# Sorted pair shares of an attention and mixture-of-experts layer: 4 KB load pieces by choice and whole stores, in place of 2 KB halves

### What does this kernel compute?

```python
def reference(x, w_qkv, w_out, w_router, b_router, w_inter, w_exp_out):
    x = x + attn(layernorm(x), w_qkv, w_out)          # linear attention, 16 heads
    h = layernorm(x)
    w = softmax(h @ w_router.T + b_router)            # 8192 x 8
    top_vals, top_idx = top_k(w, 2)                   # two choices of each token
    # each expert takes up to capacity = 1280 of the tokens that chose it
    hmid = relu(einsum('ceh,ehi->cei', taken, w_inter))
    out = einsum('cei,eih->ceh', hmid, w_exp_out) * weights
    return x + zeros.at[used_tokens].add(out)         # 8 x 1024 x 128
```

### What was edited?

Turns 1 to 5 were loaded as two halves of four tokens a partition, each with both choices: a piece of 2 KB for each choice and partition. Turn 6 was loaded whole, both choices together. Now turns 1 to 6 are each loaded by choice: one load of 512 KB for the first choice and one for the second, in pieces of 4 KB a partition. VectorE adds the residual to the first choice once the first load is in, then waits for the second load and adds it. The sums of turns 1 to 6 are made over 8 tokens at once (128x1024), and stored whole, 4 KB a partition. Turns 0 and 7 stay as they were.

```diff
-    HALVES = [(r, t, t + HALF) for r in range(1, NB - 2) for t in (0, HALF)]
-    ENDS = [(NB - 2, 0, TILES), (NB - 1, 0, HALF), (NB - 1, HALF, TILES)]
-    PIECES = QUARTERS + HALVES + ENDS
-    LOADS = [(0, 0, TILES)] + HALVES + ENDS
-    LOAD_OF = [0] * FIRST_SUMS + [1 + k for k in range(len(LOADS) - 1)]
+    ENDS = [(NB - 1, 0, HALF), (NB - 1, HALF, TILES)]
+    PIECES = QUARTERS + [(r, 0, TILES) for r in range(1, NB - 1)] + ENDS
+    LOADS = [(0, 0, TOP, 0, TILES)] + [(r, k, k + 1, 0, TILES) for r in range(1, NB - 1) for k in range(TOP)] + [
+        (r, 0, TOP, lo, hi) for r, lo, hi in ENDS]
+    LOADS_OF = [(0, 0)] * FIRST_SUMS + [(1 + 2 * r, 2 + 2 * r) for r in range(NB - 2)] + [
+        (len(LOADS) - 2, len(LOADS) - 2), (len(LOADS) - 1, len(LOADS) - 1)]
     STORES = [(0, t, t + HALF, FIRST_SUMS) for t in (0, HALF)] + [
-        (r, lo, hi, FIRST_SUMS + 1 + k) for k, (r, lo, hi) in enumerate(HALVES + ENDS)]
+        (r, lo, hi, FIRST_SUMS + 1 + k) for k, (r, lo, hi) in enumerate(PIECES[FIRST_SUMS:])]
...
             def load_pairs(n):
-                r, lo, hi = LOADS[n]
-                if r == EARLY and lo == 0:
+                r, k_lo, k_hi, lo, hi = LOADS[n]
+                if r == EARLY and k_lo == 0:
                     sp.wait_ge(h_made, CHUNKS * 2)
-                if lo == 0:
+                if lo == 0 and k_lo == 0:
                     for k in range(TURNS):
                         sp.wait_ge(shared[k], landings[r][k])
-                sp.dma_start(pair(r)[:, :, lo:hi], shares_v[numbers[r]][:, :, lo:hi]).then_inc(pair_in[n], ON_QUEUE)
+                sp.dma_start(pair(r)[:, k_lo:k_hi, lo:hi], shares_v[numbers[r]][:, k_lo:k_hi, lo:hi]).then_inc(pair_in[n], ON_QUEUE)
...
             def add_shares(n):
                 r, lo, hi = PIECES[n]
-                dve.wait_ge(pair_in[LOAD_OF[n]], ON_QUEUE)
+                dve.wait_ge(pair_in[LOADS_OF[n][0]], ON_QUEUE)
                 total_x = pair(r)[:, 0, lo:hi]
                 v.tensor_tensor(total_x, xs[:, sum_numbers[r], lo:hi, 0:D], total_x, ALU.add).then_inc(pair_summed, 1)
                 dve.wait_ge(pair_summed, n + 1)
+                dve.wait_ge(pair_in[LOADS_OF[n][1]], ON_QUEUE)
                 v.tensor_tensor(total_x, total_x, pair(r)[:, 1, lo:hi], ALU.add).then_inc(out_ready, 1)
```

### What does the profiler show before the change?

The page is one execution under the profiler, slowest core; times in us unless marked ns, Lnnn a source line. Parts: engine busy times, 40 slices in busy tenths (PEclk is TensorE's granted clock), DMA queues, the critical chain, the costliest instruction groups (busy, mean ns, idle before and its releaser), DMA issues.

```text
span 334.8 us, 7628 instructions
## 1 busy us (share of the span) xinstructions
PE 285.7 (85%) x2237; PEld 252.8 (76%) x2237; DVE 275.5 (82%) x1083; ACT 163.5 (49%) x361; POOL 211.4 (63%) x231
## 2 busy tenths in 40 slices
PE   3989999999999999989699999999999999992000
PEld 3668597878787878856379999999999999992000
DVE  6998998989898989899996887676777778967754
ACT  2564657465665656533235565656465655540000
POOL 5200177677777777777777777777777777777000
PEclk9999999999999999999989999999999999997555
DMA  6789999952112121200241212232323463139898
GB/s 185 219 288 418 363 410 410 388 169 87 50 47 74 46 73 36 65 25 27 60 104 43 65 43 71 84 98 77 92 90 104 124 221 102 49 100 399 230 411 342
DMA packets 34889, 52.64 MB, mean 157 GB/s; under 512 B 5462, under 2 KB 23990, under 8 KB 33568
## 3 DMA queue, kind: packets, MB, share of 16 engines
q1 hardware_dynamic: 26032, 37.24, 33.1%
q0 software_dynamic: 6656, 10.72, 9.7%
q10 hardware_dynamic: 2160, 4.20, 3.2%
HBM read 22.95 MB, written 33.16 MB: 168 GB/s over the span
## 4 chain that ended last, share of the span: by engine, by line
PE 42%; DVE 38%; DMA 7%; issue 6%; ACT 3%; POOL 1%; SPq 1%; ACTq 0%; DVEq 0%; POOLq 0%
PE bank L822 33%; DMA pair_late<-shares 4%; DVE stats L1178 4%; DVE xs L1175 3%; PE bank L830 3%; DVE on L1166 2%; PE bank L864 2%; DVE top_idx L1204 2%; DVE w_lo L1322 2%; DVE rnrm L1161 2%; DVE stats L1086 2%; DVE phik L1126 2%; DVE phiqt L1132 2%; DVE top_val L1199 1%; POOL shares L559 1%
## 5 line engine op out<-in xcount | busy, mean ns | idle before, releaser
L545 POOL DMA_INDIRECT places<-xs,spot x128 | 126.5, 989 | 67.4 <-issue 65.3
L559 POOL DMA_INDIRECT shares<-yo,row_tokens x80 | 78.3, 979 | 24.8 <-issue 19.3
L1483 DVE SCALAR_TENSOR_TENSOR hid_lo<-bank,hid_hi 128x512 fp32r<-128x512 f32 x80 | 55.0, 691 | 15.5 <-ACT hid_hi L1032 13.6
L1032 ACT ACTIVATE hid_hi<-bank 128x512 fp32r<-128x512 f32 x80 | 47.6, 598 | 17.7 <-PE bank L822 13.0
L822 PE MATMUL bank<-rt_hi,w_hi 128*128 128x256 f32 x160 | 48.6, 304 | 0.0
L822 PE MATMUL bank<-hid_hi,w_hi 128*128 128x256 f32 x160 | 48.5, 303 | 0.0
L822 PE MATMUL bank<-rt_lo,w_hi 128*128 128x256 f32 x160 | 45.3, 283 | 0.0
L822 PE MATMUL bank<-rt_hi,w_lo 128*128 128x256 f32 x160 | 45.2, 283 | 0.0
L822 PE MATMUL bank<-hid_lo,w_hi 128*128 128x256 f32 x160 | 45.2, 282 | 0.0
L822 PE MATMUL bank<-hid_hi,w_lo 128*128 128x256 f32 x160 | 45.1, 282 | 0.0
L1039 ACT COPY yt<-bank 128x256 f32<-128x256 f32 x40 | 14.9, 372 | 42.5 <-PE bank L822 42.5
(11 more groups left out here) (178 smaller groups left out, 644.4 us busy)
## 6 DMA issues: line engine op xcount, KB each, us to landing
shares<-zeros SPq DMA_DIRECT2D x8, 1024.0 KB
places<-empty SPq DMA_DIRECT2D x8, 720.0 KB, 9.2
rows<-places SPq DMA_DIRECT2D x40, 144.0 KB, 2.1
xs<-in_L_attn_x_dram SPq DMA_DIRECT2D x7, 512.0 KB, 4.9
pair_early<-shares SPq DMA_DIRECT2D x6, 512.0 KB, 8.1
pair_late<-shares SPq DMA_DIRECT2D x6, 512.0 KB, 8.5
w<-n_L_ffn_experts_out_dram SPq DMA_DIRECT2D x8, 256.0 KB, 5.3
w<-L_ffn_experts_inter_dram SPq DMA_DIRECT2D x8, 256.0 KB, 6.0
```

What stands on the lines that cost most here:

```text
L545: g.indirect_dma_start(out=places, out_offset=bass.IndirectOffsetOnAxis(ap=spot[:, b.n, k, t:t + 1], axis=0), in_=xs[:, b.n, t, :], in_off ...
L559: g.indirect_dma_start(out=shares, out_offset=bass.IndirectOffsetOnAxis(ap=row_tokens[:, c % KEPT, k:k + 1], axis=0), in_=yo[:, c % KEPT, ...
L1032: f(hid_hl[0][:, v, 2 * h:2 * h + 2, :].rearrange("p i n -> p (i n)"), bank[2 + 2 * v + h][:], ACT.Relu).then_inc(h_hi_ready, 1)
L1483: v.scalar_tensor_tensor(out=lo, in0=bank[2 + 2 * w + h][:], scalar=0.0, in1=hi.bitcast(F32), op0=ALU.max, op1=ALU.subtract).then_inc(h_lo ...
```

### How long did it take before?

| what | us |
|---|---|
| median of 3 runs (lowest, highest) | 338.07 (336.04, 338.79) |
| the profiled execution's own time | 336.52 |
| its span in the profile | 334.8 |
| VectorE busy in the span | 275.5 (82%) |
| TensorE matmul busy | 285.7 (85%) |
| GpSimd busy | 211.4 (63%) |
| ScalarE busy | 163.5 (49%) |

### Did it help?

The edit cost 0.61% of the run time.

The changed kernel takes 339.65 us (median of 35 runs, 337.35 to 341.17) against 337.54 us before (35 runs, 335.05 to 339.45): a ratio of 1.0061, interval 1.0044 to 1.0077, so 2.1 us slower. The forecast was 336.6 us. The profiled execution took 337.58 us with a span of 335.9 us. That is 2 us less than the median, so this one trace shows how the work runs, and not the whole loss.

A forecast was written before the change was run, and what follows sets the result against it. Memory traffic was taken to bound the end: savings of 0.5 and 1.0 us, less 0.1 for turn 6, made about 1.4 us. Taking 1.5 from the 338.07 us median gave 336.6 us, range 334.0 to 338.8.

The forecast's parts named there:

- only the speed of all traffic behind 310 us counts: Kernel's end: DMA engines' speed moving pairs and sums behind 310 us sets the time; about 1.4 us gain.
- The saving of 3.5 ns for each 2 KB packet: Behind 310 us, loads of turns 4 and 5 and stores of turns 1 to 5: 0.5 us saved over 16 engines.
- The dear start of a burst as a cost of each packet: Loads from 310 to 318 us: 32 ns more for each of 1024 packets comes down by half, 1.0 us saved.
- The way to the other side: At the end: later whole stores pile up behind loads, turn 6 loses 8 KB packets; costs 1 us, 339.1 us.
- Fewer and larger sums lie off the chain: VectorE's sums behind 310 us: fewer, larger sums gain nothing, as VectorE waits for loads there; no size given.

### Why was the prediction wrong?

**The main cause.** The change made the stores of turns 1 to 5 4 KB a partition, twice the size of before, while loads that the end waits for still ran. The DMA engines move the packets of two full queues in about equal numbers, and a packet here is one piece, so larger store pieces take bytes from the loads. From 318 to 326 us the loads had 2.27 of 3.29 MB before and 1.63 of 3.24 MB in the first trace of the changed kernel (446 packets against 441 of the stores). In a second trace of it the loads of turn 7, in pieces of 2 KB, had only a third: 0.58 of 1.66 MB in 4 us, in 289 packets against 294. With the stores of turns 1 to 5 alone put back to 2 KB pieces, and loads and sums left as the change has them, the loads had 2.06 of 3.24 MB from 318 to 326, and the kernel took 337.68 us, ratio 1.0000 to before (0.9973 to 1.0028); the changed kernel took 339.65 us and, repeated, 340.22 us. So the loss of 2.1 us hangs on the stores' being whole; the interval leaves some 0.9 us of it, at most, to something else.

The Trainium skill has a rule of this kind in "DMA: Bandwidth & Descriptors", section "Queues, rings and completion order": each DMA engine goes round its queues and switches at packet boundaries, and a packet there is a group of descriptors. By that rule, the trace agrees in the counts: 294 against 289 packets, and 419 against 419 with the stores put back. The packets that the traces count here are single pieces of 2, 4 or 8 KB, beside a few of 4 bytes.

**The step that failed: that only the speed of all traffic behind 310 us counts.** Memory traffic does set the end. But the forecast counted how much the engines move, and put at nothing how they are shared between the loads that the end waits for and the stores that it doesn't wait for. In the second trace of the changed kernel they moved 1.66 MB from 324 to 328, 2% more than the 1.63 before, so the bytes did go a little faster. But the order was worse. Stores put off fill the engines while the last half is summed; stores done early leave them empty then. Ahead of the last store the engines moved less than 150 GB/s for 2.5 us in that trace, for 1.5 us in the first one and for 1.2 us with the stores put back to 2 KB; before there was no such gap. The forecast was 1.5 us down, and the measured change is 2.1 us up. (The three runs that it started from had a median of 338.07 us, and 35 runs have 337.54, so 0.5 us of the distance between forecast and time goes the other way.)

**The saving of 3.5 ns for each 2 KB packet, 0.5 us: near enough.** Store packets of 4 KB took 65.5% of 64 us for 294, 143 ns; two of 2 KB had taken 2 x 76 ns (56.6% of 64 us for 478), so 4.5 ns were saved for each. With the loads by choice alone the kernel took 336.52 us, ratio 0.9991 (0.996 to 1.0021). The interval allows such a gain and doesn't prove it.

**The dear start of a burst as a cost of each packet, 1.0 us: wrong as well.** The forecast took it that the time by which load packets were dearer from 310 to 318 us would halve with their number. It goes with the bytes. From 310 to 318 us loads cost 113 ns for 1.9 KB before (59 ns a KB) and 206 ns for 3.7 KB after (56 ns a KB). This term was two thirds of the forecast gain.

**The way to the other side, 339.1 us: near in size, wrong in its working.** The forecast had the stores pile up behind the loads, and the last store share the engines with them. It was the reverse. The stores went through ahead of the last loads, and the last store had the engines to itself, late. That 339.1 lies near the measured 339.65 is luck.

**Fewer and larger sums lie off the chain: not contradicted.** A stretched scatter, GpSimd's sending of expert results to memory, was beside them in the traces of the changed kernel (1.96 us in place of 0.97). It was also in the trace of the kernel that stored only turns 1 to 3 whole, which took 337.38 us, ratio 0.9994. And the kernel with the stores put back to 2 KB kept the long sums at no loss. One small thing did lie on the chain: the change had VectorE wait twice for the same load of turn 7, and in its second trace the last sum started 0.49 us behind the last landing, in place of 0.13 us before and with that wait left out. Without it the kernel took 339.84 us, against 340.22 with it, too close to tell what it costs.

**What stays open.** Whole stores in part of the turns cost nothing: with turns 1 to 3 alone 337.38 us, with turns 4 and 5 alone 336.77 us (ratio 0.9973, 0.9952 to 0.9994), both with all loads by choice. One reading is that the last loads then met 2 KB stores for much of their time. In the first of these the trace had 361 load and 358 store packets from 324 to 328, of 0.70 and 0.93 MB. A second is that a late last load costs only once the store queue has run dry. Both fit, and neither was tested apart. Against the first stands that with turns 4 and 5 alone whole the last load took 15.9 us to land, the longest of all traces.

Whole stores without loads by choice gave 338.17 us, ratio 1.0017 (0.9987 to 1.0047), though the turn 7 loads had the same third of the bytes there (0.58 of 1.66 MB) and the engines the same kind of gap ahead of the last store, 2.0 us. Turn 6 in 8 KB packets had 1.17 of 1.68 MB just before, from 320 to 324, which may have made up for it. So how the smaller share becomes 2 us of loss is argued from traces and not shown.

Putting the stores back to 2 KB also made 15 stores out of 10, and no run kept the number and changed the pieces alone. A single trace doesn't place 2 us: those of one kernel differ by a microsecond in where the experts end, and the one of the changed kernel that ran in 337.58 us has the last load landing at 331.34, as late as with the stores put back (331.36).

### What carries over to other kernels?

When loads that lie on the chain run beside stores that don't, look at the packets and MB of both queues in the same window: equal packet counts mean that piece size decides who gets the bandwidth. Don't give the larger pieces to the transfer that the end doesn't wait for, and leave enough stores queued to fill the engines during the last sum. A change that moves the same bytes more efficiently can still lose by moving them in a worse order.

### What did the runs show of the hardware that was not expected?

- Equal packet counts held at several size ratios: 375 loads and 382 stores with 0.90 and 0.71 MB, 289 and 294 with 0.58 and 1.07 MB, 419 and 419 with 0.86 and 0.76 MB.
- Just after a batch of loads and stores is issued, the engines show busy but move little, in larger packets too. The repeated change, window 316:322, each value 0.15 us; its issues run from 316.6 to 319.5:

```profile
DMA  9689999999999957899987469767987986699999
GB/s 273 218 328 382 437 410 382 437 410 437 382 410 382 273 137 137 191 218 273 191 164 137 137 191 218 218 218 218 137 300 246 300 218 218 273 410 410 437 410 382
```

  For some 3 us the rate is 137 to 300 GB/s. No run took this apart.
- One scatter issued by GpSimd took 1.96 us in place of 0.97 beside sums of 128x1024 with two inputs that ran back to back on VectorE. It did in the traces of the changed kernel and with turns 1 to 3 whole; with whole sums and stores alone one took 1.57 us. Others beside such sums took 0.97 us, among them all of them with the stores put back to 2 KB; beside 128x512 sums some took 1.02 to 1.23 us. What singles out the long one is not shown. The repeated change, timelines of GpSimd and VectorE:

```profile
305.79 0.97 POOL L560 DMA_INDIRECT shares<-yo,row_tokens  x1 [0.30 <-issue]
...
308.34 1.96 POOL L560 DMA_INDIRECT shares<-yo,row_tokens  x1 [0.30 <-issue]
...
305.79 1.25 DVE L1423 TENSOR_TENSOR pair_early<-xs,pair_early 128x1024 f32<-128x1024 f32 x1
...
308.24 1.21 DVE L1423 TENSOR_TENSOR pair_early<-xs,pair_early 128x1024 f32<-128x1024 f32 x1
309.49 1.22 DVE L1426 TENSOR_TENSOR pair_early<-pair_early 128x1024 f32<-128x1024 f32 x1
```

  The long scatter ends 0.8 us into the second of the two later sums. The Trainium skill's "GPSIMD Engine Reference", section "Specifications", says that GpSimd shares its interfaces to SBUF, the memory on the chip, with VectorE and contends with instructions that have two SBUF inputs. The trace agrees only in part: the one stretched scatter had such sums beside it, and so had the one at 305.79, which took 0.97 us.
